# A new order for the first 32 jobs of a transformer layer on eight cores

### Which function is being tuned?

```python
def attn(x):                      # x: [8, 4096, 1024]
    q, k, v = ((x @ W.T + b).reshape(B, T, 16, 64).transpose(0, 2, 1, 3) for W, b in (q, k, v))
    a = softmax(where(causal, q @ k.T / 8, -inf))
    return (a @ v).transpose(0, 2, 1, 3).reshape(B, T, 1024) @ Wo.T + bo

def ffn(x):                       # W1 and W2 as -1, 0, 1, by the mean of their absolute values
    return relu(x @ quantize(W1).T + b1) @ quantize(W2).T + b2

x = x + layernorm(attn(layernorm(x)))
x = x + layernorm(ffn(layernorm(x)))
```

### Which lines change?

Tiles 2 and 3 have their statistics queued ahead of the evictions of ("v", 0, 0, 0) and ("v", 0, 1, 0); those of tiles 4 to 7 each stand one or two jobs earlier than they did, and the transposes of tiles 4 to 7 stand among the last V jobs of group 0 and the first of group 1. In group 1 all first halves now come before all second halves. The loads of tiles 8 to 11 move from the normalisation of tiles 4 to 7 to the K jobs of group 0. The first load of Wk waits for tile 6 in place of the last piece of Wv. The 9 dummy products inside the first V job are gone; 10 now stand ahead of the transpose of tile 1, and 4 ahead of that of tile 2.

```diff
--- before.py
+++ after.py
@@ -112,6 +112,10 @@
 
         qs.append(("ln1m", t))
         qs.append(("ln1b", t))
+
+    def norm_v2(t):
+
+        qs.append(("ln1a", t))
         qs.append(("ldx1", t + 4))
 
     norm_v(0)
@@ -120,39 +124,48 @@
     qjob("tr", 0)
     cast(1)
     norm_v(1)
-    cast(1)
+    cast(2)
     qjob("tr", 1)
-    cast(1)
+    stats_a(2)
     qjob("v", 0, 0, 0)
-    norm_v(2)
+    norm_v2(2)
+    stats_a(3)
     qjob("v", 0, 1, 0)
+    norm_v2(3)
+    cast(4)
     qjob("tr", 2)
-    norm_v(3)
-    cast(1)
     qjob("v", 0, 2, 0)
     qjob("tr", 3)
-    cast(1)
     qjob("v", 0, 3, 0)
-    cast(2)
     qjob("v", 0, 0, 1)
     stats_a(4)
     qjob("v", 0, 1, 1)
     norm_a(4)
+    stats_a(5)
     qjob("v", 0, 2, 1)
+    norm_a(5)
+    qjob("tr", 4)
+    stats_a(6)
     qjob("v", 0, 3, 1)
+    norm_a(6)
+    qjob("tr", 5)
+    stats_a(7)
+    qjob("v", 1, 0, 0)
+    norm_a(7)
+    qjob("tr", 6)
+    qjob("v", 1, 1, 0)
+    qjob("tr", 7)
+    cast(8)
+    qjob("v", 1, 2, 0)
+    qjob("v", 1, 3, 0)
     for t in range(4):
-        qjob("tr", 4 + t)
-        if t < 3:
-            stats_a(5 + t)
-        qjob("v", 1, t, 0)
-        if t < 3:
-            norm_a(5 + t)
-        cast((2, 1, 5, 0)[t])
         qjob("v", 1, t, 1)
     for g in range(2):
         for j in range(8):
             qjob("k", g, j)
-            if len(casts) < 24:
+            if g == 0 and j % 2 == 0:
+                qs.append(("ldx1", 8 + j // 2))
+            if j + 8 * g >= 1 and len(casts) < 24:
                 cast(1)
             if g == 1 and j % 2 == 0:
                 ln1(8 + j // 2)
@@ -922,7 +935,7 @@
                 e.wait_ge({"gamma": v_gam, "woc": v_woc, "quant": v_quant}[s[0]], s[1] + 1)
                 load_slab(slab_at[s] + 4)
 
-            e.wait_ge(m_wv[NS - 1], 16)
+            e.wait_ge(m_xb[2], 32)
             for n in range(NS, NW - NS):
                 e.wait_ge(a_cast, n - NS + 1)
                 load_weights(e, n)
@@ -1028,15 +1041,11 @@
                     i = s[1]
                     if i >= NQB:
                         ev_wait(e, qev[i - NQB], a_q, v_q)
-                    if qjobs[i] == ("v", 0, 0, 0):
-                        for c in range(0, DC, 2):
-                            m = proj(qjobs[i], pQ[i % NQB], c, c + 2)
-                            if c == 0:
-                                e.wait_ge(v_bv, 1)
-                            if c < DC - 2:
-                                warm(3)
-                        m.then_inc(t_q, 1)
-                        continue
+                    if qjobs[i] == ("tr", 1):
+                        e.wait_ge(v_bv, 1)
+                        warm(10)
+                    elif qjobs[i] == ("tr", 2):
+                        warm(4)
                     proj(qjobs[i], pQ[i % NQB], 0, DC).then_inc(t_q, 1)
                 elif s[0] == "bmm":
                     i = s[1]
```

### Where does the old version spend its time?

How to read it: one execution, slowest core, us unless ns; L and a number is a source line. 1 busy time by engine, 2 the same in 40 slices (tenths; PEclk the granted TensorE clock), 3 DMA queues, 4 the chain that set the end, 5 groups by cost and what they waited for, 6 DMA issues and landing times.

```text
span 2043.9 us, 48262 instructions; the slowest of 8 cores (2012.4 to 2043.9 us)
## 1 busy us (share of the span) xinstructions
PE 1949.0 (95%) x16791; PEld 988.0 (48%) x16791; DVE 1086.9 (53%) x1787; ACT 1349.5 (66%) x1632; POOL 235.5 (12%) x430
## 2 busy tenths in 40 slices
PE   6899999999886999999999999999999999999997
PEld 2333455444443555555555555555555554444443
DVE  4365765647785877554444444454444444554505
ACT  2655888877774778777787877778877875223130
POOL 1110011112212200011001100110011001111010
PEclk8999999999998999999999999999999999999999
DMA  8798898899999756445534553455345533434321
GB/s 277 223 241 232 263 243 266 227 197 300 298 239 245 250 155 177 112 131 151 136 111 136 146 131 115 131 151 131 110 131 149 132 107 107 133 116 117 96 74 62
DMA packets 232729, 344.97 MB, mean 169 GB/s; under 512 B 109361, under 2 KB 144177, under 8 KB 232498
## 3 DMA queue, kind: packets, MB, share of 16 engines
q1 hardware_dynamic: 180594, 157.82, 32.0%
q0 software_dynamic: 51904, 184.06, 29.0%
HBM read 250.84 MB, written 68.42 MB: 156 GB/s over the span
## 4 chain that ended last, share of the span: by engine, by line
PE 81%; issue 5%; DMA 5%; DVE 4%; ACT 4%; SPq 0%; ACTq 0%; DVEq 0%; POOL 0%; POOLq 0%
PE pF L1157 17%; PE pS L1077 13%; PE pF L1173 12%; PE pO L1097 11%; PE pS L1157 5%; PE pF L1008 5%; PE pF L1151 4%; PE pS L1173 4%; ACT s_PT L1607 3%; PE pF L1002 3%; PE pF L1182 3%; DMA s_gbuf<-w 2%; PE pS L1008 2%; PE pS L1002 1%; DMA W1Q<-s_w1r 1%
## 5 line engine op out<-in xcount | busy, mean ns | idle before, releaser
L1607 ACT ACTIVATE s_PT<-pS,s_cneg 128x1024 bf16<-128x1024 f32 (+3 forms) x1152 | 1138.4, 1040 | 304.6 <-PE pS L1077 302.2
L1097 PEld LDWEIGHTS pO<-s_kv,s_PT 128*128 128x128 bf16 x8448 | 337.1, 97 | 142.4 <-issue 9.9
L1157 PE MATMUL pF<-s_ln3T,s_w1r 128*128 128x512 bf16 x1576 | 382.2, 380 | 1.6 <-DVE s_hT L1452 1.0
L1097 PE MATMUL pO<-s_kv,s_PT 128*128 128x65 bf16 x8448 | 353.8, 193 | 4.7 <-DVE s_ot L1331 3.7
L1077 PE MATMUL pS<-s_q,s_kv 64*128 64x512 bf16 (+3 forms) x1920 | 291.8, 370 | 9.9 <-ACT s_PT L1607 4.8
L1157 PEld LDWEIGHTS pF<-s_ln3T,s_w1r 128*128 128x128 fp8e4 x1576 | 138.2, 97 | 197.0 <-issue 57.9
L1452 DVE TENSOR_SCALAR s_hT<-pF,s_b1T 128x512 bf16<-128x512 f32 x170 | 127.3, 749 | 189.7 <-PE pF L1157 189.0
L1532 ACT ACTIVATE s_rstd<-s_st,s_eps 128x1 f32<-128x1 f32 x128 | 37.7, 295 | 247.4 <-DVE s_st L1207 247.1
L1173 PE MATMUL pF<-s_w2q,s_hT 128*128 128x512 fp8e4 x640 | 154.2, 380 | 0.0
L919 POOL DMA_DIRECT2D s_gbuf<-w x128 | 72.7, 568 | 483.7 <-DVE s_gcol L1238 266.2
L1077 PEld LDWEIGHTS pS<-s_q,s_kv 64*128 64x128 bf16 x1920 | 93.0, 93 | 66.8 <-issue 27.8
(11 more groups left out here) (143 smaller groups left out, 1885.8 us busy)
## 6 DMA issues: line engine op xcount, KB each, us to landing
s_kv<-KV SPq DMA_DIRECT2D x288, 260.0 KB, 3.8
s_gbuf<-w POOLq DMA_DIRECT2D x128, 512.0 KB, 6.7
s_w1r<-W1Q POOLq DMA_DIRECT2D x128, 256.0 KB, 3.8
s_xb<-x SPq DMA_DIRECT2D x32, 512.0 KB, 7.0
s_xr<-x POOLq DMA_DIRECT2D x32, 512.0 KB, 6.6
X<-s_z POOLq DMA_DIRECT2D x32, 512.0 KB, 4.3
s_tb<-X POOLq DMA_DIRECT2D x32, 512.0 KB, 6.3
y<-s_y POOLq DMA_DIRECT2D x26, 512.0 KB, 3.9
```

Source lines behind the costliest of these rows:

```text
L1097: m = e.matmul(pO[par][:, t * 128:t * 128 + 65], s_PT[n % 4][:, par * 512 + t * 128:par * 512 + (t + 1) * 128], kv[:, vo:vo + 65], start=( ...
L1157: m = e.matmul(bank, w1[:, (fc % RG) * 1024 + k * 128:(fc % RG) * 1024 + (k + 1) * 128], s_ln3T[:, k * 512:(k + 1) * 512], start=(k == 0), ...
L1607: e.activation(hv(s_PT[n % 4][:])[:, :, lo:512], hv(pS[n % 2][:])[:, :, lo:512], AF.Exp, bias=s_cneg[:, pr:pr + 1], scale=0.125).then_inc( ...
```

### How fast was the old version?

| of the kernel before | value |
|---|---|
| median of 3 runs | 2048.09 us |
| the profiled execution, its own time | 2045.42 us |
| its span on the slowest core (core 4) | 2043.9 us |
| spans of the eight cores | 2012.4 to 2043.9 us |
| TensorE busy, whole span | 1949.0 us, 95% |
| VectorE, ScalarE busy, whole span | 1086.9 us, 1349.5 us |
| TensorE busy in 10 to 20 us, granted clock | 4.04 us, 0.57 |
| TensorE busy in 20 to 30, 30 to 40, 40 to 50 us | 6.66, 8.90, 6.61 us |
| TensorE busy in 50 to 60 us, granted clock | 5.66 us, 0.66 |
| TensorE busy in 60 to 70 us | 6.95 us |
| TensorE busy in 70 to 120 us | 50.00 us |
| share of the DMA engines busy in 10 to 20, 40 to 50, 50 to 60 us | 0.99, 0.98, 0.56 |
| chain that ended last, by engine | PE 81%, issue 5%, DMA 5%, DVE 4%, ACT 4% |

### Faster or slower?

Run time stayed within half a per cent, down by 0.44%.

| | before | after the change |
|---|---|---|
| median over all executions | 2048.09 us (15) | 2044.01 us (15) |
| ratio, after to before | | 0.9956, 95% interval 0.9936 to 0.9976 |
| the profiled execution, its own time | 2045.42 us | 2039.92 us |
| spans of its eight cores | 2012.4 to 2043.9 us | 2012.7 to 2038.4 us |
| start of the first K job, mean of its eight cores | 70.3 us (68.2 to 72.2) | 61.0 us (56.0 to 64.3) |

The kernel became faster by 0.44%, which is 9.0 us of 2048. (Both medians hold executions in which one die or both ran at a lower clock, four of the 15 after the change; the ratio and every mean of cores in this text leave them out.) The ratio is what is to be explained. The start of K is the best yardstick here, because it can be read on all eight cores; before the change their starts lay within 4 us of one another.

The account below looks back on a forecast made before the run. The prediction took the start-up as the bound, TensorE waiting for normalised tiles and PSUM banks. K's start gains 72 - 57 = 15 us, less 1 us given back: 2048 - 14 = 2034 us, range 2023 to 2045 us.

Parts of the forecast that it names:

- The start-up bounds the stretch, and what K's start gains reaches the end: From K's start at 72.17 us TensorE is full for over 40 us, so an earlier start should shorten the span.
- The wait for the first V store held back the transpose of tile 4, at 53.40 us: Group 1's first eviction came at 51.10 us, 5.65 us idle; tile 4's transpose stood behind it, after 5.68 us idle.
- The sum: K's start moves from 72 to 57 us, 15 us; less 1 us given back, 2048 - 14 = 2034 us.
- Statistics of tile 2 about 6 us sooner, first store out near 31 us: Tile 2's statistics, at 23.96 us behind an eviction, run about 6 us sooner; first V store issued near 31, not 37 us.
- The store lands near 45 us, and K follows 12 us later, near 57 us: First V store takes 13.8 us to land; six V jobs of about 1.75 us then give 55.5, called 57 us.
- K near 57 us: The first K job was to start near 57 us in place of 72 us, a gain of 15 us.
- 1 us is given back behind K: In the K stage, Wq, stores of K and loads of tiles 8 to 11 meet, costing 1 us.
- The other side: Wk comes too late for K: Wk, asked for near 31 us or later, collides with V stores; last pieces cast near 75 us, time about 2051 us.

Follow-up runs that it names:

- the early part put back to the old one: Changed kernel with the steps up to the first half-1 job of V in old order and dummies back in the first V job; mean of cores 2024.9 us, ratio 0.9985.

### Why the prediction held, and which term of it was too large

The forecast was 2034 us from 2048.09, a gain of 14 us, within 1%. Measured were 9.0 us (0.44%, interval 0.24 to 0.64%): the mechanism held in the main, the gain was too large. **The main cause of the gain** is the new order of the jobs of the second group of four tiles: with that order put back to the old one, and all the rest of the change kept, the eight cores took 2030.4 us on average, against 2030.2 us before the change and 2020.8 us with it; K's start went back from 61.0 us to 69.5 us (70.3 us before the change). Point by point:

- *The start-up bounds the stretch, and what K's start gains reaches the end.* This held. K started 9.3 us earlier (one execution of eight cores each), and the mean of all cores and executions fell by 9.4 us (2030.2 to 2020.8). Three other kernels bear it out: with the early part put back to the old one, with Wk asked for as early as before, and with Wk asked for behind the first V store, K started 6.3, 11.5 and 12.7 us earlier than before the change, and the mean of cores was 5.3, 10.3 and 10.5 us lower. In the one profiled execution of each kernel the cores' mean fell only from 2027.2 to 2025.2 us; such a mean scatters by 3 to 4 us from one execution to the next, so that a single pair could not have shown the gain.
- *The wait for the first V store held back the transpose of tile 4, at 53.40 us.* A misreading: that transpose was tile 5's, and tile 4 had been transposed at 42.39 us. The wait held back tiles 5 to 7. The sum does not use it.
- *Statistics of tile 2 about 6 us sooner, first store out near 31 us.* The statistics came 4 to 8 us sooner; the store was issued at 32.8 us on average (37.7 before), 1.8 us later than forecast.
- *The store lands near 45 us, and K follows 12 us later, near 57 us (six V jobs, 10.5 us, and 1.5 us of slack).* These are the terms that were mis-sized. On six of the eight cores the path was the one forecast: the store, issued at 33.2 us, landed at 47.5 us, TensorE paused 1.4 to 3.7 us ahead of the transpose of tile 7 (0.75 us on the other two), and K started at 62.3 us. The store's own 14.3 us were as in the sum (13.8). It landed 2.5 us late, mostly because it was issued late, and K came 14.8 us behind the landing in place of 12. The sum had left out that tile 7 stands behind the eviction that waits: from the landing to its transpose passed 2.4 us (eviction, VectorE's small step, ScalarE's normalisation). The other 12.5 us were the transpose and the six V jobs, which took 10.8 us where the clock was full. On five of the six cores part of them ran at 1.2 GHz, most of all on core 0 (13.5 us), where two jobs took 5.96 us in place of 3.62.
- *K near 57 us.* On the two other cores K started at 56.0 and 57.9 us, and that these are the forecast's figures is luck. Their stores landed at 33.9 and 37.0 us, no eviction of the second group's first job waited for one, and K's start was set by the rest of the chain. The same was seen on all eight cores with Wk asked for behind the store: it landed in 3.0 to 3.8 us, and K started at 57.6 us. So 57 us is about what is left when the store costs nothing, and the forecast reached it with a store of 13.8 us. The 13.8 us also were no property of the store but the price of what was in flight beside it. In sum K gained 9.3 us where the forecast had 15.
- *1 us is given back behind K.* Of the 9.3 us, 7.6 us were left at the first exponential, so 1.7 us were given back in that execution. The forecast looked for this in the K stage, but it came at the V jobs of group 2: on one core TensorE waited 1.16 and 2.70 us there for transposes done by DMA, on another 3.08 us for a squaring of weights that stood in ScalarE's queue behind a late statistic. Before the change the longest such wait on any core was 0.32 us.
- *The other side: Wk comes too late for K.* It never did. Asked for as late as 33 to 36 us, it was cast in time, and K started at 57.6 us. The new wait of Wk was worth nothing either: with the old one the mean of cores was 2019.9 us.

How the store and Wk shared the DMA engines is seen on the slowest core after the change, where the store was issued at 32.91 us. The DMA view of 33 to 38 us and then of 39 to 46 us, by queue (packets, MB, share of the 16 engines); q0 carries Wk, q1 the store:

```profile
q0 software_dynamic: 311, 1.15, 97.7%
```

```profile
q0 software_dynamic: 463, 1.69, 84.8%
q1 hardware_dynamic: 449, 0.47, 18.8%
```

For the first 5.7 us the store moved nothing, and only Wk's packets did; on the six cores that asked for Wk first, the store's first packet came 3.9 to 5.7 us behind its issue, on the two others 0.9 us. From then on the two queues moved almost the same number of packets, 449 and 463, but the store's were about 1.0 KB each and Wk's about 3.7 KB, so the store got 0.47 MB of 2.16. The Trainium skill, "DMA: Bandwidth & Descriptors", section "Queues, rings and completion order", says that each DMA engine takes turns between the queues that have work, a packet at a time; the trace agrees in 39 to 46 us, by its nearly equal packet counts. What held the store's first packet back is not shown.

What stays open: how much of the 3 us from the early part is the clock and how much the order on VectorE. Without the dummies K started at 62.5 us, with the old dummies at 63.1 us, with all of the early part old at 64.0 us; each rests on one execution of eight cores. Open too is how the gain of the new order in the second group divides between its two parts, the tiles' steps moved forward and the first halves put before the second halves.

### What carries over to other kernels?

When an in-order engine holds an eviction that waits for a buffer's store, put everything that later work needs (statistics, normalisations, transposes) in front of that eviction, and use up one buffer wholly before the first job that needs the next one; here that order was worth 6 to 9 us of K's start, and with all the rest of the change but without it the kernel was no faster than before (2030.4 against 2030.2 us). Look then for what still stands behind the eviction, as tile 7's normalisation did here (2.4 us from the store's landing to its transpose). Read a transfer's time to landing as a statement on what was in flight beside it, and before it enters a sum look for a core or a tile where it ran alone. Where cores differ by 30 us from causes that the change does not touch, compare a milestone on all cores and not the end of the slowest one.

### What did the runs show of the hardware?

- A store of 528 KB landed in 3.0 to 4.5 us when it was issued ahead of a 4 MB burst of loads on another queue (ten cores, two kernels), and in 12.8 to 15.4 us when it was issued 1.7 to 3.3 us behind the first of them (six cores of the changed kernel). A lead of 0.2 us was enough on the one core that had it (30.62 against 30.79 us on core 4: 3.3 us); the burst's first packet moved 2.8 us behind the store's issue there. Where that packet moved 0.0 to 0.2 us behind the store's issue, the store took 10.3 to 14.6 us (three cores of the kernel with the old order in group 1, two of the one without dummies).
- While both queues moved, their packet counts were almost equal (449 and 463 in 7 us), and the bytes went by the size of a packet (about 1.0 and 3.7 KB).
- The 31.5 us between the slowest and the fastest core of the kernel before, cores 4 and 5, arose in one stage. By the same instructions of ScalarE, core 4 was 3.5 us behind core 5 at 416 us, 31.4 us at 679 us and 31.5 us at 2000 us. The windows view of the kernel before, 416 to 679 us and 700 to 2000 us, cores 4 and 5:

```profile
416.00:679.00 263.00, 223.29 (x2159) 114.07 (x2156) 181.10 (x265) 184.29 (x209) 53.58 (x94) 0.94 1.05 255
700.00:2000.00 1300.00, 1293.87 (x11402) 667.33 (x11400) 629.04 (x1039) 871.27 (x1025) 127.69 (x234) 1.00 0.46 128
```

```profile
416.00:679.00 263.00, 247.27 (x2435) 127.90 (x2434) 203.58 (x291) 205.51 (x230) 62.30 (x107) 0.99 0.99 283
700.00:2000.00 1300.00, 1294.28 (x11247) 665.73 (x11246) 620.33 (x1029) 847.50 (x1005) 122.32 (x227) 1.00 0.45 124
```

In the first stretch core 4 was granted 0.94 of the clock and did 2159 products, core 5 had 0.99 and did 2435; in the second both had 1.00. TensorE was also idle for 39.7 us of the first stretch on core 4 and for 15.7 us on core 5, so that the clock alone does not make up the lag; which of the two came first is not shown. Half clock in that stage came to 7 to 38 us per core before the change and 14 to 34 us after it.
